# An adaLN transformer block on eight cores: local attention over score tiles in token order, with k scaled out of PSUM

### What is the reference?

```python
h = shift_token(x)                        # second half of the channels comes from the token before
q, k, v = split(h @ wqkv, 3)              # 8 heads of 64
q = l2norm(q) * q_scale ; k = l2norm(k) * k_scale
q, k = rotary_xpos(q, k)                  # q*cos*scale + rotate_half(q)*sin*scale ; k with 1/scale
# windows of 64 queries; keys of the own window and of the one before
sim  = einsum('bhwid,bhwjd->bhwij', q * 8.0, k)
mask = (i < j) | (i > j + 64) | (j == -1)
attn = softmax(where(mask, -max, sim))
o = einsum('bhwij,bhwjd->bhwid', attn, v) ; x = x + o @ wo
x = x + (a * gelu(g)) @ w2 + b2           # after a layer norm and w1
```

### What was edited?

Scores: q and k of a pair of heads lie transposed as `[128 rows = 2 heads x 64, tokens]`, and each head and window is a product of its own, on 64 rows and 64 columns of the array, into both score banks. One scoring step takes four heads. The mask is added and the maximum taken by one VectorE instruction per 128x128 block, which multiplies by the inverse norm of q on the way and writes to SBUF; the exponential then runs from SBUF. k is multiplied by its inverse norm by VectorE as it leaves PSUM, before the rotation. The sum of the two rotated parts is made by TensorE, as a pair of transposes that accumulate in PSUM. Contexts use products with 64 columns of weights; VectorE alone copies them, once for four heads. The mask product, the zeroing of `qz` and the two VectorE passes `rotate` and `scale` are gone. All interleaving strings are new.

```diff
-NR = [2 * QUAD, 3]
+NR = [2 * QUAD, 4]
...
+    near = lambda back: unseen((back >= 0) & (back <= WINDOW))
+    masks = np.concatenate([np.zeros((P, P), np.uint16), unseen(first >= 0), near(first), near(second)], axis=1)
...
-        qz = each("qz", [P, HL // 2, NW, 2, WINDOW])
-        kT = each("kT", [P, HL // 2, NW, WINDOW])
+        qkT = each("qkT", [P, 2, HL // 2, T])
...
-        QB, VB = [0, 1, 0, 0], [1, 1]
+        QB, VB = [0, 1, 0, 1], [0, 1]
...
                     for n in range(NU):
                         pool.wait_ge(S["l_raw"][s], l * NU + n + 1)
+                        pool.wait_ge(S["l_rawk"][s], l * NU + n + 1)
... scores
-                    mm(o, identb, mask_local, start=True, stop=False)
-                        last = mm(o[:, w * P:(w + 1) * P], q, k[:, lo:hi + 1:hi - lo, :], start=False, stop=w == NW - 1)
+                for c in range(NH):
+                    s, l, g = half_of(c)
+                    need("l_qkT", s, l * NU + (g + 1) * NT)
+                    pe.wait_ge(maxed, NC + 2 * c)
+                    for p in range(2):
+                        for t in range(NT):
+                            cols = slice(p * T + t * P, p * T + (t + 1) * P)
+                            for j in range(2):
+                                rows = slice(j * DH, (j + 1) * DH)
+                                for w in range(2):
+                                    to = slice(w * WINDOW, (w + 1) * WINDOW)
+                                    q = qkT[s][rows, 0, 2 * g + p, t * P + w * WINDOW:t * P + (w + 1) * WINDOW]
+                                    key = t * (1 + w) * WINDOW
+                                    last = mm(ps_s[to, j, cols], q, qkT[s][rows, 1, 2 * g + p, key:key + P], start=True, stop=True)
... contexts
-                    for w in range(NW):
-                        last = mm(ps_v[:, cols], vl[s][:, VTILE[w], of], pt[:, cols], start=True, stop=True)
+                        for tile, cols, of in ((0, slice(0, P), 0), (NT, slice(P, P + WINDOW), 2 * P),
+                                               (1, slice(P + WINDOW, T), 2 * P + WINDOW)):
+                            for j in range(2):
+                                last = mm(ps_v[j * DH:(j + 1) * DH, lo + cols.start:lo + cols.stop], vl[s][:, tile, v:v + DH],
+                                          pt[:, at_q:at_q + cols.stop - cols.start], start=True, stop=True)
... qkv on TensorE
                 def qk(n):
                     if n >= 2:
-                        need("l_sq", s, l * NU + (1, 3)[n - 2])
+                        for done in ("l_sq", "l_raw", "l_rawk"):
+                            need(done, s, l * NU + n - 1)
...
-                        last = nc.tensor.transpose(DB[n % 2][s][:, j * P:(j + 1) * P], rot1[s][:, n, j * P:(j + 1) * P], ident)
+                        mm(DB[n % 2][s][:, cols], rot1[s][:, n, cols], ident, start=j == 0, stop=False, is_transpose=True)
+                        last = mm(DB[n % 2][s][:, cols], rot2[s][:, n, cols], ident, start=False, stop=j == HL // 2 - 1,
+                                  is_transpose=True)
... ScalarE
-                    A(raw[s][:, n, :], DB[QB[n]][s], ACT.Copy).then_inc(S["l_raw"][s], 1)
                     A(squares[s][:, n % 2, :], DB[QB[n]][s], ACT.Square).then_inc(S["l_sq"][s], 1)
+                    A(raw[s][:, n, 0:UW // 2], DB[QB[n]][s][:, 0:UW // 2], ACT.Copy).then_inc(S["l_raw"][s], 1)
...
-                    A(kT[s][:, pairs, t::NT, :], ...)            # and two qz copies of 64x256
+                    A(qkT[s][:, :, 2 * g:2 * g + 2, t * P:(t + 1) * P],
+                      DB[n % 2][s].rearrange("p (a h t) -> p a h t", a=2, t=P), ACT.Copy).then_inc(S["l_qkT"][s], 1)
...
-                        A(prob[1][:, slot, cols], ps_s[:, i % NSB, cols], ACT.Exp, bias=nmx[1][:, slot, w:w + 1],
+                        A(p[:, cols], p[:, cols], ACT.Exp, scale=-1.0, bias=nmx[1][:, slot, b:b + 1],
... VectorE
-                    V_.tensor_reduce(nmx[1][:, i % NR[1], :], ps_s[:, i % NSB, :].rearrange("p (w k) -> p w k", w=NW),
+                            last = V_.tensor_tensor_reduce(
+                                out=prob[1][:, slot, b * P:(b + 1) * P], in0=ps_s[:, j, p * T + t * P:p * T + (t + 1) * P],
+                                in1=mask_local[:, t * P:(t + 1) * P], scale=rn[s][:, 2 * g + t, h:h + 1], scalar=3.4e38,
+                                op0=ALU.add, op1=ALU.min, accum_out=nmx[1][:, slot, b:b + 1])
...
-                def rotate(n): ... rot1 = rot1 + rot2                       # 128x512
-                def scale(n):  ... rot1 = rot1 * rn, broadcast over a head  # 128x512
+                def keys(n):
+                    need("l_newton", s, 3 * (2 * l + n // NT + 1))
+                    k = DB[QB[n]][s][:, UW // 2:].rearrange("p (h d) -> p h d", d=DH)
+                    V_.tensor_tensor(raw[s][:, n, UW // 2:].rearrange("p (h d) -> p h d", d=DH), k,
+                                     rn[s][:, n, HL // 2:].rearrange("p (h b) -> p h b", b=1).broadcast_to(k.shape), ALU.mult
+                                     ).then_inc(S["l_rawk"][s], 1)
```

More of the change, by code:

```diff
@@ L43 @@
 QK_SCALE = 8.0
-BF16_ONE, BF16_MASKED, BF16_UNSEEN = 0x3F80, 0xFF62, 0x7F62
+BF16_UNSEEN = 0x7F62
 NU = 2 * NT
@@ L60 @@
 NQ = NC // QUAD
-BLOCK_AT = [0, 2, 1, 3]
-VTILE = [0, 0, 2, 1]
+NH = NS * DEPTH * 2
 def exps_done(i):
@@ L75, in sums_done @@
 def sums_done(i):
-    return min(i, NC) // QUAD + max(i - NC, 0)
+    return min(i, NC) // QUAD + max(i - NC, 0) // 2
 def evac_by_vector(i):
@@ L86 @@
     "pe": (
[L87 to L89 removed]
+        "aaaaasaasaatsttttstbtvtbtvtbbtstbbtvtbbtsataaatvtstaaatatvtstatatvtbbtbbatatvtbtbatavbbbabaaabbsaasb"
+        "bttvbbtbbtbsvbaaaastaatvtbbatavabbaaabbaabbbaabbbbbaaaaabbsasbbbtbtbsbtvstaatvtaatvatbabvabbababaaab"
+        "bbbbb"),
     "act": (
[L91 to L92 removed]
+        "aaaaaaeeeaeeekeeeeekeaebeecbkecbbbbebekecebeekeeceeekeceaeekeacaakacaacababaaabbabaeebbebebbbbbebeae"
+        "eaaabbaaabbaaabbaabaaabbabeebbebbebbeeeeaaababbb"),
     "dve": (
[L94 to L96 removed]
+        "aaaammmmarmmmrmarmkmkrmkmrmkrmkmrkmbrkbkmkmmbmrkrbkmmkmmrkrmkmmkamrrkmkmmkmrrkakkaaakaakaaakaaaabaaa"
+        "abbbmbmbbbbbrmmrbbkbkbrbbbrcbkkmmcramrkmrkrcakkcaaababaaaaabaabbaaabaaaabbababbbbbbbmbmbbbbrbmmrkrkr"
+        "mmkcrmkrmkrckrakckacabaaaabbbbbb"),
     "pool": (
[L98 removed]
+        "lllnlnnnnnnnnnnnnnnnaaaabnnbnnbbnnnnaaaabbbnnbnnnnnn"),
 }
@@ L121, in host_constants @@
     back = i[:, None] - i[None, :]
[L122 to L129, removed]
+    unseen = lambda keep: np.where(keep, 0, BF16_UNSEEN).astype(np.uint16)
+    near = lambda back: unseen((back >= 0) & (back <= WINDOW))
+    first = back[:P, :P]
+    second = first + np.where(np.arange(P) < WINDOW, WINDOW, 0)[:, None]
+    masks = np.concatenate([np.zeros((P, P), np.uint16), unseen(first >= 0), near(first), near(second)], axis=1)
     mean = np.full((P, P), 1.0 / P)
@@ L166, in each @@
             return [sb(f"{name}{s}", shape, dt) for s in range(NS)]
[L169 to L172, removed]
+        masks = sb("masks", [P, 2 * T], U16)
+        mask_causal, mask_local = masks[:, 0:T].bitcast(BF16), masks[:, T:].bitcast(BF16)
         lnmats = sb("lnmats", [P, 2 * P + QG + NS])
@@ L299, in mlp_place, with half_of @@
             return next((ap, NHC * l + k + 1) for k, step in enumerate(steps) for gk, ck, ap in step if (gk, ck) == (g, c))
[L301 to L305, removed]
+        def half_of(c):
+            return c // 2 % NS, c // (2 * NS), c % 2
         def at(s, n):
@@ L378, in _ @@
             follow("pool", l=scales(), n=norms(), a=cosines(0), b=cosines(1))
-        N_ZERO = 2 * NS
+        N_ZERO = NS
         @block.tensor
@@ L476, in contexts @@
                     yield
[L477 to L487, removed]
-                        last = mm(ps_v[:, cols], vl[s][:, VTILE[w], of], pt[:, cols], start=True, stop=True)
+                for c in range(NH):
+                    s, l, g = half_of(c)
+                    pe.wait_ge(kept, NC + 2 * (c + 1))
+                    if g == 0:
+                        need("l_v_mid", s, 32 * (l + 1))
+                    if c:
+                        pe.wait_ge(ctx_kept2, c)
+                    else:
+                        pe.wait_ge(ctx_kept, NQ)
+                    for p in range(2):
+                        pt, lo = probT[1][:, (NC + 2 * c + p) % NPT[1], :], p * T
+                        for tile, cols, of in ((0, slice(0, P), 0), (NT, slice(P, P + WINDOW), 2 * P),
+                                               (1, slice(P + WINDOW, T), 2 * P + WINDOW)):
+                            for j in range(2):
+                                v = (4 * g + 2 * p + j) * DH
+                                at_q = of + j * P
+                                last = mm(ps_v[j * DH:(j + 1) * DH, lo + cols.start:lo + cols.stop], vl[s][:, tile, v:v + DH],
```

(72 more changed lines are left out.)

61 lines of the change are left out of this document (14 added, 47 removed).

### What does the profiler show before the change?

The page is one execution under the profiler, slowest core; times in us unless marked ns, Lnnn a source line. Parts: engine busy times, 40 slices in busy tenths (PEclk is TensorE's granted clock), DMA queues, the critical chain, the costliest instruction groups (busy, mean ns, idle before and its releaser), DMA issues.

```text
span 204.2 us, 3362 instructions; the slowest of 8 cores (199.8 to 204.2 us)
## 1 busy us (share of the span) xinstructions
PE 172.0 (84%) x1026; PEld 119.6 (59%) x1026; DVE 146.8 (72%) x406; ACT 136.6 (67%) x450; POOL 86.4 (42%) x100
## 2 busy tenths in 40 slices
PE   7899789989999877979747989889588499999774
PEld 4474354557556544865446779544344388987552
DVE  1236887656886999368999664759999999775553
ACT  2237898778779624486646974579299679844663
POOL 7050883653548940046680260066439642440000
PEclk9999999999999996699999999999999969999999
DMA  6999200000000010000020000000200200000000
GB/s 165 270 331 294 107 3 0 0 3 0 2 3 2 2 43 12 0 0 0 2 51 3 0 2 3 0 0 0 51 0 3 53 0 0 2 3 0 0 26 26
DMA packets 2961, 7.46 MB, mean 37 GB/s; under 512 B 512, under 2 KB 1280, under 8 KB 2816
## 3 DMA queue, kind: packets, MB, share of 16 engines
q1 hardware_dynamic: 2656, 6.73, 10.9%
q10 hardware_dynamic: 288, 0.53, 1.1%
HBM read 5.94 MB, written 0.26 MB: 30 GB/s over the span
## 4 chain that ended last, share of the span: by engine, by line
PE 43%; DVE 30%; ACT 14%; issue 7%; DMA 3%; POOL 1%; DVEq 0%; ACTq 0%
PE ps_v L473 6%; PE ps_t L453 6%; PE ps_v L488 5%; DVE rot L942 4%; PE ps_d L552 4%; DVE ss L910 4%; PE ps_s L415 3%; PE ps_d L610 3%; DMA wmod<-in_wmod 3%; PE ps_s L438 3%; ACT prob_causal L643 3%; ACT qz L743 3%; DVE probT L840 3%; DVE prob_causal L816 2%; DVE rot L274 2%
## 5 line engine op out<-in xcount | busy, mean ns | idle before, releaser
L354 POOL TENSOR_TENSOR prob_causal<-prob_causal,inv_causal 128x256 f32<-128x256 f32 (+1 forms) x32 | 25.8, 828 | 23.2 <-DVE inv_causal L847 23.1
L360 POOL TENSOR_TENSOR prob_local<-prob_local,inv_local 128x512 f32<-128x512 f32 x16 | 17.3, 1084 | 41.3 <-DVE inv_local L851 41.3
L643 ACT ACTIVATE prob_causal<-prob_causal,nmx_causal 128x128 f32<-128x128 f32 x64 | 28.3, 444 | 9.6 <-DVE nmx_causal L816 9.6
L370 POOL TENSOR_TENSOR rot<-raw,table 128x512 f32<-128x512 f32 x16 | 22.5, 1407 | 23.7 <-ACT raw L715 23.7
L840 DVE COPY probT<-ps_t 128x384 f32<-128x384 f32 (+1 forms) x40 | 24.3, 608 | 5.9 <-PE ps_t L453 5.3
L653 ACT ACTIVATE prob_local<-ps_s,nmx_local 128x128 f32<-128x128 f32 x64 | 22.6, 367 | 8.2 <-DVE nmx_local L823 8.0
L569 PE MATMUL ps_d<-w_qkv,hs 128*128 128x512 f32 x48 | 24.1, 607 | 2.6 <-DVE hs L879 2.3
L453 PE MATMUL ps_t<-tables,prob_causal 128*128 128x128 f32 x96 | 16.8, 285 | 5.6 <-DVE probT L840 5.1
L453 PEld LDWEIGHTS ps_t<-tables,prob_causal 128*128 128x128 f32 x96 | 10.5, 141 | 15.8 <-issue 13.0
L488 PE MATMUL ps_v<-probT,vl 128*128 128x128 f32 x128 | 17.5, 281 | 2.4 <-DVE probT L840 2.2
L488 PEld LDWEIGHTS ps_v<-probT,vl 128*128 128x128 f32 x128 | 16.1, 195 | 4.3 <-DVE probT L840 2.7
(11 more groups left out here) (116 smaller groups left out, 390.5 us busy)
## 6 DMA issues: line engine op xcount, KB each, us to landing
w_qkv<-in_wqkv SPq DMA_DIRECT2D x1, 1536.0 KB, 13.9
vl<-vl SPq DMA_DIRECT2D x8, 128.0 KB, 2.4
w<-in_w SPq DMA_DIRECT2D x1, 768.0 KB, 16.0
w_v<-in_wv SPq DMA_DIRECT2D x1, 512.0 KB, 8.4
w_oa<-in_wo_a SPq DMA_DIRECT2D x1, 512.0 KB, 9.4
w_ol<-in_wo_l SPq DMA_DIRECT2D x1, 512.0 KB, 14.7
wmod<-in_wmod ACTq DMA_DIRECT2D x1, 384.0 KB, 6.7
w<-in_w SPq DMA_DIRECT2D x1, 384.0 KB, 16.3
```

Source lines behind the costliest of these rows:

```text
L354: last = nc.gpsimd.tensor_tensor(p, p, inv[0][:, two, t:t + 1].broadcast_to(p.shape), ALU.mult)
L370: nc.gpsimd.tensor_tensor(rot1[s][:, n, :].rearrange("p (a h d) -> p a h d", a=2, d=DH), raw[s][:, n, :].rearrange("p (a h d) -> p a h d", ...
L643: A(p[:, cols], p[:, cols], ACT.Exp, scale=-1.0, bias=nmx[0][:, slot, t:t + 1], accum_out=sums[0][:, slot, t:t + 1]).then_inc(exped, 1)
```

### What were the times without the change?

| what | value |
|---|---|
| time, median of 3 runs | 203.94 us (203.74 to 204.46) |
| the profiled execution | 205.97 us, span of its slowest core 204.2 us |
| busy over the span | PE 172.0, DVE 146.8, ACT 136.6, POOL 86.4 us |
| granted TensorE clock, core 4 | 0.975 of full speed in the mean |
| chain that ended last | PE 43%, DVE 30%, ACT 14%, issue 7%, DMA 3%, POOL 1% |
| GpSimd cosines, then its sines, each unit | 1407 ns, 879 ns |
| ScalarE copy, square of a unit (128x512) | 593 ns, 596 ns |
| VectorE sum of squares of a unit, sines of a unit | 676 ns, 477 ns |
| VectorE 128x256 out of PSUM (xn, L864) | 419 ns |
| ScalarE copies of a transposed unit | kT 377 ns, qz 2 x 372 ns |
| VectorE clamp, then three refinement steps, of two units | 583, then 625 + 452 + 304 ns |

### What did the forecast say?

VectorE was taken to bound the q/k stages and TensorE the attention stages. Saving 8 us in four q/k stages plus 2 from TensorE's attention, less 2 for the serial order, gave 204 - 8 = 196 us, range 189 to 204.

### Faster or slower?

| what | before | after |
|---|---|---|
| time, median | 204.2 us (203.74 to 204.51) | 198.9 us (196.86 to 200.93) |
| the same on a second chip, beside the experiments | 205.7 us | 197.2 us (196.76 to 197.72) |
| busy, median of the cores: PE | 168.3 us | 162.7 us |
| DVE | 147.0 us | 133.6 us |
| ACT | 136.6 us | 123.8 us |

A forecast was written before the change was run, and what follows sets the result against it.

The forecast's parts named there:

- What bounds the kernel: VectorE paces the q/k stages, busy 20.30 of 21.00 us; TensorE paces the attention stages, 20.51 of 22.00 us.
- VectorE lighter by 9 us: Whole kernel: 5.2 us net off VectorE per q/k stage, part given back in attention, about 9 us lighter at the end.
- 64 masked maxima: VectorE in attention: sixteen of 0.286 us, plus 0.083 each for accumulators, replace four 0.685 us reductions; 3.2 us more per sequence and layer.
- ScalarE, forecast some 16 us lighter: ScalarE over the kernel: loses some 4 us of work per sequence and layer.
- TensorE's attention cheaper by 0.5 us per job: Attention jobs: no mask products and cheaper context steps save about 0.5 us each, 8 us, partly where TensorE is the bound.
- The doubled transposes: TensorE in q/k stages: twice the transposes, about 0.44 us per unit, 7 us in all, where it has room.
- 2 us from TensorE's attention: Attention stages: the part of TensorE's saving counted in the forecast time, 2 us.
- Two microseconds in each of four stages: q/k stages: of 21 us of VectorE work removed only 2 us per stage count on the path, 8 in all.
- The serial order costs 2 us: q/k stages: rotation and later projections wait for scaled k; 17 to 18 us per stage, as now; 2 us lost.
- The way to a slower kernel: q/k chain, stretched by the other sequence's masked maxima in VectorE's queue, adds 2 us per layer: 207 us; chance of slower 0.16.

### Why the prediction came out as it did

**The forecast and the outcome.** The forecast was 196 us, 189 to 204, and faster; the kernel took 198.9 us in one set of runs and 197.2 us in another, against 204.2 and 205.7 before, a ratio of 0.963 to 0.971. The main cause is what the forecast named: VectorE paced the stages in which q and k are made, and the change takes its two 128x512 passes per unit away. Taking only those passes away from the old kernel gave 192.7 us, a ratio of 0.941, or 12.1 us of 204.2. Taking 10.9 us of TensorE's busy time out of the old kernel's attention gave 1 per cent.

**The time by stages.** Each layer has a pair of q/k stages (from sequence a's first q/k product to ScalarE's last copy of b's transposed q and k) and then an attention stage (from there until b's attention output is added). In us, median over the eight cores of one profiled execution each; "old, no passes" is the old kernel without VectorE's two passes, "old, light" the old one with 10.9 us of TensorE's attention work left out, "new + passes" the changed kernel with 32 passes of 128x512 added to VectorE, "new, twice" the changed one with every local score and context product issued twice:

| stretch | old | new | old, no passes | old, light | new + passes | new, twice |
|---|---|---|---|---|---|---|
| until the first q/k product | 58.5 | 64.3 | 58.6 | 56.6 | 64.2 | 64.9 |
| q/k pair, layer 1 | 53.4 | 46.7 | 47.9 | 52.5 | 59.6 | 49.0 |
| attention, layer 1 | 15.3 | 14.6 | 15.3 | 14.3 | 14.6 | 17.8 |
| q/k pair, layer 2 | 41.9 | 36.1 | 36.3 | 42.3 | 49.5 | 38.5 |
| attention, layer 2 | 15.9 | 15.8 | 15.9 | 14.1 | 15.8 | 19.6 |
| the rest | 15.8 | 15.3 | 15.8 | 15.8 | 15.3 | 15.3 |

VectorE's passes move the q/k pairs and leave the attention stages where they are, taken away or added; TensorE's products move the attention stages. (Medians of stretches don't add up to the microsecond: the whole went from 200.8 to 193.4 us.)

**What bounds the kernel: right for both kinds of stage.** The forecast had VectorE at 20.30 of 21 us setting the pace of the q/k stages; with its two passes gone it was busy 14.85 of 21 us there, and each pair became 5.5 to 5.6 us shorter. It had TensorE at 20.51 of 22 us as the bound of the attention stages. That holds too: doubled products lengthened them by 3.2 and 3.8 us and the light ones shortened them by 1.0 and 1.8, while 26.8 us more on VectorE changed nothing there. But these two stages are only 31 of 201 us, so TensorE's large busy share over the whole kernel says little: 10.9 us less work bought about 2 us in all.

**VectorE lighter by 9 us: the direction right, the size off, for a reason not foreseen.** It became 13.4 us lighter. The items of the sum held: 18.2 us for 64 masked maxima (forecast 64 x 0.286 = 18.3; one took 343 ns, but they overlap, which the forecast didn't count), 5.2 us for reading their accumulators, 6.2 us for scaling k, 5.5 for the context copies. What was missing is the collision with GpSimd. The sines that VectorE makes are the same instruction in both kernels, 128x256, and went from 477 to 939 ns, 7.1 us more in all. In return the small norm steps on 128x16 ran shorter: four kinds of them took 15.7 us before and 7.3 us after. Together with the removed passes, the old maxima and the old context copies these rows make 11.4 of the 13.4 us. ScalarE, forecast some 16 us lighter, became 12.8 us lighter. No run takes its time alone away, but without the passes it was busy 20.33 of 21 us in the old kernel's q/k stage, so its relief (15.07 of 21 after the change) may well count there. The scaling of k now releases VectorE's sines and GpSimd's cosines together; in a run in which the cosines came well ahead of the sines, these were back at a median of 420 ns.

**TensorE's attention cheaper by 0.5 us per job: half of what it was.** Four heads take a score step of 1.10 us and a context step of 1.12 us; before, two heads took about 1.1 us of scores with the mask and about 0.9 us of contexts, from the first product of a step to the first of the next. That is 0.9 us less per job of two heads. The price had been taken from the contexts alone; the score products, 64 rows by 64 columns, overlap even more. The doubled transposes cost the 7 us that were forecast (9.4 us of busy time before, 16.3 after). Yet the forecast's 2 us from TensorE's attention were too many: where TensorE sets the pace, the attention stages became 0.7 and 0.1 us shorter. Why so little of the saving arrives there stays open.

**Two microseconds in each of four stages: the total nearly right, by terms that missed and cancelled.** This is the step that failed. Net of 2 us for the serial order, the forecast had 6 us from the q/k stages. Their pairs became 6.7 and 5.8 us shorter, 12.5 in all, twice as much. Against that stands a loss that the sum didn't have: a's first q/k product came 5.8 us later. With the 0.8 us of the attention stages and 0.5 of the rest that makes 8.0 us, as forecast, so the nearness of the total is partly luck. The loss fell on the first layer: sequence a had its attention output at 112.4 us against 112.1, and b at 126.2 against 127.1. With the passes alone removed and the old interleaving kept, a was 5.1 us ahead at that first point (107.0 us). The traces show one candidate for it: the new interleaving lets a's first layer norm wait. In the old kernel TensorE took it up at once, in the new one only behind a context step, a score step and three batches of transposes of the causal attention. VectorE's instruction that ends the residual, then TensorE's timeline, in the changed kernel:

```profile
55.43 0.47 DVE L887 SCALAR_TENSOR_TENSOR x1T<-ps_d,mods,xT 128x256 f32<-128x256 f32 x1
...
56.11 1.52 PE L455 MATMUL ps_v<-probT,rot 128*64 128x256 f32 x16
...
59.29 0.60 PE L484 MATMUL ps_d<-x1T,lnmats 128*128 128x256 f32 x2
...
66.53 0.70 PE L555 MATMUL ps_d<-w_qkv,hs 128*128 128x512 f32 x1
```

and in the kernel before:

```profile
53.49 0.48 DVE L901 SCALAR_TENSOR_TENSOR x1T<-ps_d,mods,xT 128x256 f32<-128x256 f32 x1
...
54.02 0.70 PE L496 MATMUL ps_d<-x1T,lnmats 128*128 128x256 f32 x2 [0.34 <-DVE x1T L901]
...
59.62 1.88 PE L569 MATMUL ps_d<-w_qkv,hs 128*128 128x512 f32 x4
```

The product waits 3.4 us in the one and 0.05 us in the other, and a's first projection comes 5.8 us later (median of the cores). That this queue order is what ate the first layer's gain was tried by no run.

**The serial order costs 2 us: not settled.** The forecast feared that GpSimd's rotation, which must wait for the scaled k, would stretch a stage, and put it at 17 to 18 us, as long as before. Both numbers were too small: from the first q/k product to the last copy of transposed q and k the median core took 29.8, 23.5, 26.1 and 26.6 us in the four stages before and 24.2, 28.2, 23.7 and 22.5 us after (the forecast's stage ends one copy earlier, at the last transpose). The stage became shorter in three of four, so the feared lengthening didn't come about on the whole. The longer one, b's in layer 1, began 5.1 us earlier than before, beside the end of a's late one, and ended 0.6 us earlier. The changed kernel with k scaled at once, ahead of the sums of squares, took 209.1 us: ScalarE then waited 20.0 us for the clamped sums instead of 5.6 us. That run changed VectorE's queue and so couldn't price the serial order, which stays open.

**The way to a slower kernel** was VectorE's queue stretching that chain. It didn't happen, but it was a real way: with 26.8 us of busy time put back on VectorE, for which nobody waited, the changed kernel took 225.0 us, 27.8 us more. Added time came through about one for one, by stages all of it in the q/k pairs; TensorE's clock was lower too (0.88 to 0.91 instead of 0.93 to 0.96), and its share isn't separated.

**An account by rates, and why not to trust it.** From the two runs that took work away, VectorE's busy time was worth 12.1 / 23.6 = 0.51 us per us and TensorE's 2.1 / 10.9 = 0.19. The change took 13.4 us from the one and 5.6 us from the other: 6.8 + 1.1 = 7.9 us by this estimate, where the two ratios make it 5.9 and 7.6 us of 204.2. The sum comes near, but the stages say otherwise: 12.5 us gained in the q/k pairs, 0.8 in the attention stages, 5.8 lost ahead of them.

**The clock.** It was not the same in all kernels: over the profiled cores its mean was 0.962 before, 0.946 in the changed kernel and 0.985 in the old one without the passes. One profile of the changed kernel had 0.81 from 141 us on; there the second attention stage took 17.3 us instead of 15.8 at 1.00, and the pair of q/k stages ahead of it, two thirds of which lay under 0.81, 37.0 instead of 36.1. What the difference in the mean costs the changed kernel isn't shown.

### What carries over to other kernels?

When engines run fixed queues, ask which engine is full in each stage, then remove work from that one alone in a throw-away kernel and read the time of each stage: here 23.6 us off VectorE gave 12 us, all in the q/k stages, and 10.9 us off TensorE gave 2, most in the attention stages, though TensorE's busy share over the whole was the larger. Folding an addition into accumulating transposes and a scale into an instruction that reads the data anyway moves work from the full engine to one with room. After such a change look again at what the other engine's queue does at the same moment, and compare stage by stage, since a new order can give back in one place what it gained in another, and a total can come out right by errors that cancel.

### What did the runs show of the hardware?

**VectorE and GpSimd hold each other up.** The sines on VectorE are a product of two tiles in SBUF. Alone they took 410 to 426 ns. In the changed kernel, where three of the sixteen were that short, they took 939 ns in the mean and up to 1491 beside a GpSimd product. The two queues in the changed kernel, VectorE first (start, us):

```profile
145.21 0.95 DVE L266 TENSOR_TENSOR rot<-raw,table 128x256 f32<-128x256 f32 x1
...
147.25 0.41 DVE L266 TENSOR_TENSOR rot<-raw,table 128x256 f32<-128x256 f32 x1
```

```profile
145.14 0.73 POOL L266 TENSOR_TENSOR rot<-raw,table 128x256 f32<-128x256 f32 x1
145.83 1.47 POOL L359 TENSOR_TENSOR rot<-raw,table 128x512 f32<-128x512 f32 x1
147.26 0.98 POOL L266 TENSOR_TENSOR rot<-raw,table 128x256 f32<-128x256 f32 x1
```

The first sine starts 0.07 us after GpSimd's product and takes 0.95 us: it ends 0.29 us after that one, and GpSimd's next, started meanwhile, takes 1.47 us; the second starts 0.01 us ahead of a GpSimd product and takes 0.41 us, and it is GpSimd's that is long, 0.98 instead of 0.73 us. In the run that scaled k at once, where the cosines were mostly over before the sines began, thirteen of the same sixteen instructions of VectorE were back at their short time (the three times are minimum, median and maximum):

```profile
L266 DVE TENSOR_TENSOR rot<-raw,table x16: 410/420/908, 77.5 to 170.0; 128x256 f32<-128x256 f32 x16
```

The Trainium skill, "SBUF — State Buffer", section "Who interferes with whom", says that a VectorE instruction with two SBUF inputs contends with a GpSimd instruction that reads SBUF, and that issue order decides which of the two blocks, until the first is done. The trace agrees, in both directions, with the 0.95 and the 0.98 us above. Scaling k reads PSUM and one SBUF tile: it took 418 ns in the mean and on no core over 426.

**Small array tiles overlap well.** A score step is 16 fp32 products of 128 columns, each on 64 rows by 64 columns. It took 1.10 us. A full-width fp32 product of 128 columns took 0.22 us in the old kernel's queue (a context step of four took about 0.89 us to the start of the next step), so one after another the 16 would need 3.5 us by this estimate: about three run beside each other, on average. The Trainium skill, "TensorEngine Tiling (Array Packing)", section "Theoretical Speedup", gives up to 2x where a dimension is 64 or less; for two halvings that makes an estimate of 4x, and the 3.2x of this case lies under it.
